# Attention block with int4 weights: each engine's order from one list schedule over the whole program, in place of three

## Chip, cores and metric

One core of one Trainium2 chip runs the kernel. The metric is the device time of one execution in microseconds (us), the median of several runs.

## What is computed

A block of 1024 tokens with 512 channels: a layer norm scaled and shifted by a modulation, attention with 32 query heads in 8 key/value groups (head size 128, causal softmax, rotary positions), and a feed-forward layer with a dense 512x512 product, a router and two of eight low-rank experts. The attention's weights are int4 codes with a scale for each 128 input rows.

```python
sa, ca, ga, sb, cb, gb = the six rows of (_silu(L0_c) @ L0_wmod)
ga = (2 * (ga >= 0) - 1) * jnp.maximum(jnp.abs(ga), 0.25)   # gb the same
h = _layernorm(x) * (1 + ca) + sa
q, k, v = [_dequant_matmul(h, qw, scales) for each of q, k, v]
q, k = rope(q), rope(k)
attn = softmax(where(causal, q @ k.T / sqrt(128), min))
x = x + ga * _dequant_matmul(attn @ v, qw_o, scales_o)
h = _layernorm(x) * (1 + cb) + sb
x = x + gb * (h @ W_base.T + b_base + top-2 LoRA experts of h)
```

## The kernel before

Everything stays in SBUF between the first loads and the last store. Products are in float32: each operand is split in a high and a low part, and a product is three matmuls (high by high, low by high, high by low: `product`, lines 1229 to 1231; the scores have their own, lines 1297, 1298 and 1301, with the mask on line 1300).

The work is cut into **tasks**, each of one engine. For each of the eight key/value groups:

- **project j.kt** (PE, line 1269, four matmuls): input block kt = 0..3 of projection j, where j = 0 is the key, 1 to 4 are the queries, 5 is the value. It writes one of two PSUM slots. **first_part j** (ACT, line 887) scales the first block into a ring of three SBUF buffers; **combine j.kt** (DVE, line 1058) adds blocks 1 to 3. The ring's third buffer is the tile `w_f`, the others are `proj_f`. A slot is free for the second task behind it when its reader has ended; the projections and then the scores take the two slots by turns.
- **rotate j.c** (DVE, line 1071), **swap** (ACT), **rot_sum** (POOL, lines 752 and 754), **rot_high** (ACT, line 827) and **rot_low** (POOL, line 746): the rotary positions, in two halves c, and the split.
- **turn_v** (PE), **v_high** (ACT), **v_low** (DVE, line 1076): the value projection, turned and split.
- For query tiles t in the order 7, 0, 6, 1, 5, 2, 4, 3: **scores t.h** (PE), **max** (DVE, line 1097), **exp** (ACT, line 900), **inverse** (DVE, line 1082), **norm** (POOL, line 783); then for each key block kb **turn t.kb** (PE, line 1310: probabilities turned into one of two PSUM banks), **high** (ACT, line 827, `pt_hi`), **low** (DVE, line 1102, `pt_lo`), **values t.kb** (PE, line 1229 on). A tile ends with **ctx_high** (ACT), **ctx_low** (DVE, line 1107), **output t** (PE, 12 matmuls, also line 1229 on) and **add t** (DVE, line 1088), which adds the share of the group to `acc`. `ctx_ps` and `out_ps`, which values and output write, are single PSUM banks.
- **codes**, **scale_o**, **high_o**, **low_o**: the int4 weights of projections and output, made ready.

The opening also has the layer norm, the columns of the modulation (**mod_columns**, DVE, lines 1020 and 1023), its rows (PE) and the two **gates** made from them (**gate 0** and **gate 1**, DVE, lines 1035 to 1038). The closing has the second layer norm (among it **affine**, ACT, line 840, four instructions, and **h_high**, ACT, line 827), the router, the experts and the dense product.

Each engine executes its list `orders[engine]` from front to back, and waits inside a task on semaphores of the tasks that it depends on. The lists come from list schedules that run while the program is built, on estimated costs: at each step the engine that can start first takes, among its tasks whose predecessors are done, the one with the longest way of costs to the end plus a number per kind (`favour`); PE first chooses between filling work (scores, projections) and the rest, so that the one is not more than `lead` behind the other. Before, there are three schedules: `single_orders(opening_tasks())`, one lap from `lap_orders()` that is repeated seven times, and `single_orders(closing_tasks())`. The projections of group g+1 and its tile 7's scores (the early tasks) lie in lap g. The three lists are put one behind the other:

```python
orders = {engine: [(0, *task) for task in opening[engine]]
          + [(lap + ahead, kind, a, b) for lap in range(LAST) for kind, a, b, ahead in lap_order[engine]]
          + [(LAST, *task) for task in closing[engine]] for engine in ("pe", "act", "dve", "pool")}
```

## Time and profile before

| | us |
|---|---|
| median of 3 runs | 1098.43 (1098.39 to 1098.88) |
| the profiled execution | 1099.04 |
| its span in the profile | 1097.2 |
| start of scores 7.0 of groups 0, 2, 3, 7 (end of the opening; laps; start of the last group) | 94.50, 206.68, 325.28, 918.46 |
| end of the last matmul | 1091.3 |
| TensorE's mean granted clock | 0.98 |

The time is that of one launch on the core; the span is the part of it from the first to the last instruction that the profile has. The stretches in the table are cut where PE starts the first score product of a group, since this is the same place in each lap.

### The profile page before, as it was taken

What the parts mean: (1) busy time and instruction counts of PE and PEld (TensorE: products, weight loads), DVE (VectorE), ACT (ScalarE), POOL (GpSimd) and SP (SyncE); (2) the same over time, 40 slices, a digit from 0 to 9 for tenths busy, and PEclk for the clock granted to TensorE, in tenths of its full rate; (3) what the DMA queues carried; (4) which work ended last, traced back from release to release, by engine and by line L of the source; (5) the groups of instructions that cost most, each with busy time, mean ns of one, the idle gap of its engine ahead of it and who ended that gap; (6) DMA issues with size and microseconds to landing.
All of it is one profiled execution on the core that took longest, in us unless ns stands there. A gap on an engine that the chain in (4) does not pass through costs nothing.

```text
span 1097.2 us, 15239 instructions
## 1 busy us (share of the span) xinstructions
PE 1027.6 (94%) x5292; PEld 817.2 (74%) x5292; DVE 838.0 (76%) x1252; ACT 657.7 (60%) x1300; POOL 659.7 (60%) x636
## 2 busy tenths in 40 slices
PE   2667999999999999999999999999999999999887
PEld 1434888788778887788778877888778877787665
DVE  7797769877896779686987789677968698677545
ACT  3625756756675757575666667575757576565610
POOL 2487456935594539655693559453965479456850
PEclk9978999999999999999999999999999999999989
DMA  5501110021001100021002100110011101311002
GB/s 196 220 1 39 54 44 1 1 77 59 0 1 59 50 28 1 25 69 44 1 1 78 59 1 1 58 60 18 1 30 63 44 1 39 92 35 49 21 1 77
DMA packets 21436, 46.59 MB, mean 42 GB/s; under 512 B 3560, under 2 KB 3824, under 8 KB 20848
## 3 DMA queue, kind: packets, MB, share of 16 engines
q1 hardware_dynamic: 21360, 45.63, 12.7%
q8 instruction: 42, 0.69, 0.3%
q14 instruction: 34, 0.28, 0.1%
HBM read 43.52 MB, written 2.10 MB: 42 GB/s over the span
## 4 chain that ended last, share of the span: by engine, by line
PE 83%; DVE 11%; issue 3%; ACT 2%; POOL 1%; DMA 0%; DVEq 0%; SPq 0%; ACTq 0%; POOLq 0%
PE bank L1269 14%; PE bank L1229 12%; PE bank L1230 12%; PE bank L1231 12%; PE bank L1310 11%; PE bank L1301 7%; PE bank L1297 6%; PE bank L1298 6%; PE bank L1300 2%; DVE proj_f L1058 2%; DVE prob L1020 1%; DVE prob L1071 1%; DVE w_f L1058 1%; DVE prob L1000 1%; DVE ctx_lo L1107 1%
## 5 line engine op out<-in xcount | busy, mean ns | idle before, releaser
L783 POOL TENSOR_SCALAR prob<-prob,inv_sum 128x1024 f32<-128x1024 f32 (+7 forms) x256 | 195.0, 771 | 232.4 <-DVE inv_sum L1082 230.5
L827 ACT ACTIVATE pt_hi<-bank 128x512 fp32r<-128x512 f32 x288 | 171.5, 598 | 155.4 <-PE bank L1310 103.4
L1102 DVE TENSOR_TENSOR pt_lo<-bank,pt_hi 128x512 fp32r<-128x512 f32 x288 | 196.9, 684 | 54.3 <-ACT pt_hi L827 53.3
L900 ACT ACTIVATE prob<-bank,neg_max 128x1024 f32<-128x1024 f32 (+7 forms) x256 | 188.3, 740 | 81.5 <-DVE neg_max L1097 80.7
L1097 DVE TENSOR_REDUCE neg_max<-bank 128x1 f32<-128x1024 f32 (+5 forms) x192 | 183.4, 955 | 62.1 <-PE bank L1301 60.5
L1310 PE MATMUL bank<-ident,prob 128*128 128x128 f32 x1152 | 172.6, 273 | 1.8 <-DVE pt_lo L1102 1.8
L1310 PEld LDWEIGHTS bank<-ident,prob 128*128 128x128 f32 x1152 | 141.6, 141 | 31.0 <-DVE pt_lo L1102 3.4
L1269 PE MATMUL bank<-h_hi,w_hi 128*128 128x512 f32 x384 | 135.1, 434 | 21.8 <-DVE proj_f L1058 11.7
L1301 PE MATMUL bank<-k_hi,q_lo 128*128 128x512 f32 (+5 forms) x384 | 152.2, 396 | 0.0
L1297 PE MATMUL bank<-k_hi,q_hi 128*128 128x512 f32 (+5 forms) x384 | 138.9, 362 | 4.0 <-ACT prob L900 3.8
L752 POOL TENSOR_TENSOR proj_f<-proj_f,cos_s 128x512 f32<-128x512 f32 x64 | 91.7, 1433 | 75.7 <-ACT rot_b L827 75.7
L1058 DVE SCALAR_TENSOR_TENSOR proj_f<-bank,scales,proj_f 128x1024 f32<-128x1024 f32 x96 | 123.7, 1288 | 14.3 <-PE bank L1269 10.7
L1298 PE MATMUL bank<-k_lo,q_hi 128*128 128x512 f32 (+5 forms) x384 | 132.3, 345 | 0.0
L1269 PE MATMUL bank<-h_lo,w_hi 128*128 128x512 f32 x384 | 124.6, 407 | 0.0
L1229 PE MATMUL bank<-pt_hi,v_hi 128*128 128x512 f32 x288 | 123.2, 428 | 0.2
L1230 PE MATMUL bank<-pt_lo,v_hi 128*128 128x512 f32 x288 | 113.8, 395 | 0.0
L1231 PE MATMUL bank<-pt_hi,v_lo 128*128 128x512 f32 x288 | 113.6, 394 | 0.0
L1229 PE MATMUL bank<-wo_hi,ctx_hi 128*128 128x512 f32 x256 | 104.7, 409 | 5.5 <-DVE ctx_lo L1107 5.5
L1269 PEld LDWEIGHTS bank<-h_hi,w_hi 128*128 128x128 f32 x384 | 66.4, 195 | 50.1 <-DVE proj_f L1058 20.4
L1230 PE MATMUL bank<-wo_lo,ctx_hi 128*128 128x512 f32 x256 | 101.4, 396 | 0.0
L1231 PE MATMUL bank<-wo_hi,ctx_lo 128*128 128x512 f32 x256 | 101.2, 395 | 0.0
L754 POOL TENSOR_TENSOR proj_f<-proj_f,rot_b 128x512 f32<-128x512 f32 x64 | 88.2, 1378 | 5.0
(140 smaller groups left out, 1902.3 us busy)
## 6 DMA issues: line engine op xcount, KB each, us to landing
w_int<-in_qkv_w SPq DMA_DIRECT2D x32, 384.0 KB, 3.0
w_int<-in_o_w SPq DMA_DIRECT2D x32, 256.0 KB, 2.6
w_f<-in_o_s SPq DMA_DIRECT2D x32, 256.0 KB, 3.6
prob<-in_hid SPq DMA_DIRECT2D x4, 512.0 KB, 10.6
acc<-in_mod_t SPq DMA_DIRECT2D x2, 1024.0 KB, 8.4
acc<-in_wmod SPq DMA_DIRECT2D x1, 2048.0 KB, 10.4
prob<-in_mod_t SPq DMA_DIRECT2D x2, 1024.0 KB, 7.8
out_x<-acc SPq DMA_DIRECT2D x8, 256.0 KB, 2.1
```

Of the source, the lines that this page charges most:

```text
L783: ins = pool.tensor_scalar(probs(t, g), probs(t, g), inv_sum[:, u:u + 1], 1.0, ALU.mult, ALU.mult)
L900: ins = act.activation(probs(t, h + i), ps, ACT.Exp, bias=neg_max[:, u:u + 1], scale=1.0, accum_out=row_sum[:, u:u + 1])
L1097: dve.tensor_reduce(neg_max[:, u:u + heads(t)], src, AX.X, ALU.max, negate=True).then_inc(max_done, 1)
L1102: dve.tensor_tensor(pt_lo[:, u, :], pt_ps[u][:, :], f32(pt_hi[:, u, :]), ALU.subtract).then_inc(pt_lo_done, 1)
L1229: pe.matmul(dst, left[0], right[0], start=start, stop=False)
L1230: pe.matmul(dst, left[0], right[1], start=False, stop=False)
L1231: return pe.matmul(dst, left[1], right[0], start=False, stop=stop)
L1269: mm = pe.matmul(slot_of("project", j, kt)[:, c * CH:(c + 1) * CH], w_hi[:, kt, j * HD:(j + 1) * HD], h[:, kt, c * CH:(c + 1) * CH], start ...
L1297: pe.matmul(dst, qh, k_hi[:, c:e], start=True, stop=False)
L1298: pe.matmul(dst, qh, k_lo[:, c:e], start=False, stop=False)
L1301: mm = pe.matmul(dst, ql, k_hi[:, c:e], start=False, stop=True)
L1310: mm = pe.transpose(pt_ps[u][:, h * P:(h + 1) * P], probs(t, h, kb * P, (kb + 1) * P), ident[:, :])
```

## The change

All eight groups, the opening and the closing stand in one table (`program_tasks`), and one call of the list schedule makes the order of each engine (`program_orders`). The number per kind of task comes from a table, with a second one for group 0 and a third for group 7 added to it. A few estimated costs are different, and a signal between engines counts by the pair of engines. The code that issues instructions, its waits, and the set of tasks on each engine are the same; only their order differs. Lines of the build are one higher.

```diff
-SIGNAL, LOAD = 0.1, 5.0
+LOAD = 5.0
...
-            work.add("pe", 0.87, "project", j, kt, [slot_reader(SLOTS.index(("project", j, kt))), ("codes", kt, 0, 0)])
-        work.add("act", 0.95, "first_part", j, 0, [("project", j, 0, 0), ("scales", 0, 0, 0), room])
+            work.add("pe", 0.95, "project", j, kt, [slot_reader(SLOTS.index(("project", j, kt))), ("codes", kt, 0, 0)])
+        work.add("act", 1.0, "first_part", j, 0, [("project", j, 0, 0), ("scales", 0, 0, 0), room])
...
-        work.add("dve", 0.65, "rotate", j, c, [("combine", j, KT - 1, 0), ("swap", j - 1, c, 0) if j else ("turn", ORDER[0], ORDER[0], 1)])
+        work.add("dve", 0.95, "rotate", j, c, [("combine", j, KT - 1, 0), ("swap", j - 1, c, 0) if j else ("turn", ORDER[0], ORDER[0], 1)])
...
-CLOSING_FAVOUR = {"normed": -36, "turn_h": -10, "dense": -14, "final": -14, "ctx_high": 14, "add": 8, "affine": 6, "exp": -6,
-                  "high": -6, "output": -4, "values": -4, "inverse": -4, "low": -2, "max": 2}
...
+LEAD = 37.7
+FAVOUR = {"add": -4.1, "combine": 22.9, "ctx_low": 12.6, "exp": -8.4, "first_part": -10.9, "high": -7.8, "high_o":
...
+def signal(producer, consumer):
+
+    if producer == "pe":
+        return 0.2 if consumer != "pe" else 0.0
+    return 0.23 if consumer == "pe" else 0.12
...
-        opening, lap_order = single_orders(opening_tasks(), 40.0), lap_orders()
-        closing = single_orders(closing_tasks(), 36.0, CLOSING_FAVOUR)
...
+        orders, _ = program_orders()
```

What this does to the order at three places (rows give line, operation, tiles and shape; `x2` is two in a row):

DVE at the end of the opening, before: combines (`proj_f<-bank` and `w_f<-bank`), gate 1 (the four rows with `gates`), rotates (`prob<-proj_f`), the first max (`neg_max<-bank`) next behind these rows.

```order
L1058 SCALAR_TENSOR_TENSOR proj_f<-bank,scales,proj_f 128x1024
L1035 TENSOR_SCALAR gates<-bank 128x512
L1036 TENSOR_SCALAR gates<-gates 128x512
L1037 TENSOR_TENSOR prob<-bank,gates 128x512
L1038 SCALAR_TENSOR_TENSOR gates<-prob,gates 128x512
L1071 TENSOR_TENSOR prob<-proj_f,sin_s 128x512
L1058 SCALAR_TENSOR_TENSOR proj_f<-bank,scales,proj_f 128x1024
L1071 TENSOR_TENSOR prob<-proj_f,sin_s 128x512
L1058 SCALAR_TENSOR_TENSOR proj_f<-bank,scales,proj_f 128x1024 x2
L1071 TENSOR_TENSOR prob<-proj_f,sin_s 128x512 x2
L1058 SCALAR_TENSOR_TENSOR w_f<-bank,scales,w_f 128x1024 x3
```

Here gate 1 stands ahead of ten combines and rotates, and the last two rotates of the projections stand in a row.

The same engine and place after, up to the second max, with the same names.

```order
L1059 SCALAR_TENSOR_TENSOR w_f<-bank,scales,w_f 128x1024
L1072 TENSOR_TENSOR prob<-proj_f,sin_s 128x512
L1059 SCALAR_TENSOR_TENSOR w_f<-bank,scales,w_f 128x1024
L1072 TENSOR_TENSOR prob<-proj_f,sin_s 128x512
L1059 SCALAR_TENSOR_TENSOR w_f<-bank,scales,w_f 128x1024
L1098 TENSOR_REDUCE neg_max<-bank 128x1
L1036 TENSOR_SCALAR gates<-bank 128x512
L1037 TENSOR_SCALAR gates<-gates 128x512
L1038 TENSOR_TENSOR prob<-bank,gates 128x512
L1039 SCALAR_TENSOR_TENSOR gates<-prob,gates 128x512
L1098 TENSOR_REDUCE neg_max<-bank 128x1
```

Gate 1 has moved from the middle of the combines to between the maxima of scores 7.0 and 7.1, and the last two rotates have a combine between them.

DVE at the end of a lap's projections, before: `w_f<-bank` are the combines of projection 5, `prob<-proj_f` the rotates of projection 4, `pt_lo` low, `acc<-bank` add.

```order
L1088 TENSOR_TENSOR acc<-bank,acc 128x512
L1058 SCALAR_TENSOR_TENSOR proj_f<-bank,scales,proj_f 128x1024 x2
L1102 TENSOR_TENSOR pt_lo<-bank,pt_hi 128x512
L1071 TENSOR_TENSOR prob<-proj_f,sin_s 128x512 x2
L1058 SCALAR_TENSOR_TENSOR w_f<-bank,scales,w_f 128x1024 x2
L1102 TENSOR_TENSOR pt_lo<-bank,pt_hi 128x512
L1058 SCALAR_TENSOR_TENSOR w_f<-bank,scales,w_f 128x1024
L1097 TENSOR_REDUCE neg_max<-bank 128x1
L1102 TENSOR_TENSOR pt_lo<-bank,pt_hi 128x512
L1097 TENSOR_REDUCE neg_max<-bank 128x1
```

Here both rotates stand ahead of combine 5.1, and between combines 4.2 and 4.3 (`x2`) and them there is one low.

The same engine and place after, with the same names.

```order
L1089 TENSOR_TENSOR acc<-bank,acc 128x512
L1059 SCALAR_TENSOR_TENSOR proj_f<-bank,scales,proj_f 128x1024 x2
L1072 TENSOR_TENSOR prob<-proj_f,sin_s 128x512
L1103 TENSOR_TENSOR pt_lo<-bank,pt_hi 128x512
L1059 SCALAR_TENSOR_TENSOR w_f<-bank,scales,w_f 128x1024
L1072 TENSOR_TENSOR prob<-proj_f,sin_s 128x512
L1059 SCALAR_TENSOR_TENSOR w_f<-bank,scales,w_f 128x1024
L1103 TENSOR_TENSOR pt_lo<-bank,pt_hi 128x512
L1059 SCALAR_TENSOR_TENSOR w_f<-bank,scales,w_f 128x1024
L1103 TENSOR_TENSOR pt_lo<-bank,pt_hi 128x512
```

The rotates now stand on either side of combine 5.1; add, that of tile 2 here where it was tile 5's, stands ahead of combine 4.2 in both.

ACT in the last group, from ctx_high of tile 4 to ctx_high of tile 3, before: `pt_hi` is high, `w_int<-bank,mod_col` affine of the second layer norm, `h_hi` its h_high, `w_hi<-w_f` the high part of a block of the dense weights, `k_hi<-prob` the high part of the experts' second factor.

```order
L827 ACTIVATE ctx_hi<-bank 128x512
L840 ACTIVATE w_int<-bank,mod_col 128x128 x4
L827 ACTIVATE w_hi<-w_f 128x768
L840 ACTIVATE w_int<-bank,mod_col 128x128 x4
L827 ACTIVATE h_hi<-w_int 128x4x128
L827 ACTIVATE pt_hi<-bank 128x512
L827 ACTIVATE h_hi<-w_int 128x4x128
L827 ACTIVATE pt_hi<-bank 128x512
L827 ACTIVATE k_hi<-prob 128x512
L827 ACTIVATE pt_hi<-bank 128x512
L827 ACTIVATE ctx_hi<-bank 128x512
```

Two affines, an h_high and the weights stand here between ctx_high of tile 4, the first row, and tile 3's second high, the first `pt_hi`.

The same engine after, from before tile 3's first high (the second of `x2`).

```order
L828 ACTIVATE k_hi<-prob 128x512
L828 ACTIVATE pt_hi<-bank 128x512 x2
L828 ACTIVATE ctx_hi<-bank 128x512
L828 ACTIVATE pt_hi<-bank 128x512
L841 ACTIVATE w_int<-bank,mod_col 128x128 x4
L828 ACTIVATE h_hi<-w_int 128x4x128
L828 ACTIVATE pt_hi<-bank 128x512 x2
L828 ACTIVATE ctx_hi<-bank 128x512
```

Between ctx_high of tile 4 and tile 3's second high nothing is left; one affine and one h_high stand behind that high, and the rest has moved ahead of these rows.

## Rows read from the trace of the kernel before

**Rows 1.** The page: busy time, and the chain that ended last.
```profile
PE 1027.6 (94%) x5292; PEld 817.2 (74%) x5292; DVE 838.0 (76%) x1252; ACT 657.7 (60%) x1300; POOL 659.7 (60%) x636
...
PE 83%; DVE 11%; issue 3%; ACT 2%; POOL 1%; DMA 0%; DVEq 0%; SPq 0%; ACTq 0%; POOLq 0%
```

**Rows 2.** Busy time by stretch; its head line names the columns.
```profile
core 0: us, PE busy (x) PEld busy (x) DVE busy (x) ACT busy (x) POOL busy (x), PEclk, DMA share, GB/s
36.58:94.50 57.92, 42.22 (x112) 25.55 (x112) 52.29 (x53) 23.87 (x34) 38.85 (x26) 0.82 0.14 59
...
206.68:325.28 118.60, 117.67 (x631) 95.26 (x630) 93.58 (x136) 76.86 (x151) 73.86 (x71) 1.00 0.10 32
918.46:1035.28 116.82, 111.05 (x618) 89.14 (x616) 80.45 (x137) 70.85 (x157) 73.81 (x80) 1.00 0.18 55
1035.28:1091.50 56.22, 51.55 (x208) 38.10 (x208) 26.52 (x67) 10.79 (x23) 20.42 (x19) 0.91 0.05 19
```

**Rows 3.** Timeline of DVE in the opening: start us, us, instruction.
```profile
79.62 0.68 DVE L1035 TENSOR_SCALAR gates<-bank 128x512 f32<-128x512 f32 x1
...
83.38 0.69 DVE L1071 TENSOR_TENSOR prob<-proj_f,sin_s 128x512 f32<-128x512 f32 x1
...
88.48 3.39 DVE L1071 TENSOR_TENSOR prob<-proj_f,sin_s 128x512 f32<-128x512 f32 x2
...
96.33 1.23 DVE L1097 TENSOR_REDUCE neg_max<-bank 128x1 f32<-128x1024 f32 x1 [0.49 <-PE bank L1301]
```

**Rows 4.** Timeline of PE behind the opening; brackets: idle before, releaser.
```profile
103.21 0.47 PE L1297 MATMUL bank<-k_hi,q_hi 128*128 128x512 f32 x1 [2.58 <-ACT prob L900]
...
108.24 0.47 PE L1297 MATMUL bank<-k_hi,q_hi 128*128 128x128 f32 x1 [1.11 <-ACT prob L900]
```

**Rows 5.** Timeline of POOL at the same place.
```profile
101.79 1.28 POOL L746 TENSOR_TENSOR q_lo<-proj_f,q_hi 128x512 fp32r<-128x512 f32 x1
```

**Rows 6.** The chain of waits through one lap's projections: start us, us, what.
```profile
297.61 0.94 PE bank L1269 x4
298.55 0.44 PE bank L1310 x4
...
302.22 0.24 PE bank L1230
...
306.38 1.19 PE bank L1269 x4
...
311.26 1.13 PE bank L1269 x4
```

**Rows 7.** Timeline of DVE at the end of those projections.
```profile
318.23 1.28 DVE L1058 SCALAR_TENSOR_TENSOR proj_f<-bank,scales,proj_f 128x1024 f32<-128x1024 f32 x1 [0.34 <-PE bank L1269]
...
320.03 2.62 DVE L1071 TENSOR_TENSOR prob<-proj_f,sin_s 128x512 f32<-128x512 f32 x2
322.57 2.66 DVE L1058 SCALAR_TENSOR_TENSOR w_f<-bank,scales,w_f 128x1024 f32<-128x1024 f32 x2
```

**Rows 8.** Waits of PE in the lap: us in total, times, longest.
```profile
PE bank L1229 <- DVE ctx_lo L1107: 0.5, 1, 0.5
```

**Rows 9.** DVE by line in the lap: busy, mean ns, idle before.
```profile
L1102 DVE TENSOR_TENSOR pt_lo<-bank,pt_hi 128x512 fp32r<-128x512 f32 x37 | 25.3, 684 | 6.3 <-ACT pt_hi L827 6.2
...
L1071 DVE TENSOR_TENSOR prob<-proj_f,sin_s 128x512 f32<-128x512 f32 x8 | 8.1, 1032 | 0.1
...
L1088 DVE TENSOR_TENSOR acc<-bank,acc 128x512 f32<-128x512 f32 x8 | 5.5, 687 | 5.6 <-PE bank L1231 5.6
```

**Rows 10.** Waits of PE in the last group.
```profile
PE bank L1229 <- DVE ctx_lo L1107: 2.3, 3, 1.4
```

**Rows 11.** Timeline of ACT in the last group.
```profile
1023.48 1.51 ACT L840 ACTIVATE w_int<-bank,mod_col 128x128 f32<-128x128 f32 x4
1024.85 0.87 ACT L827 ACTIVATE w_hi<-w_f 128x768 fp32r<-128x768 f32 x1
...
1027.47 0.65 ACT L827 ACTIVATE pt_hi<-bank 128x512 fp32r<-128x512 f32 x1
```

More of the change, by code:

```diff
@@ L151 @@
             "high_ffn": "high_o", "low_ffn": "low_o"}
-SIGNAL, LOAD = 0.1, 5.0
-def early(task):
-    return task[0] in EARLY or (task[0] in ("scores", "max", "exp", "inverse", "norm") and task[1] == ORDER[0])
+LOAD = 5.0
 DEPTH = (4, 2)
@@ L203, in opening_tasks @@
-    work.add("pool", 3.5, "zero", 0, 0, [("mod_rows", 1, 0, 0)])
-    work["exp", ORDER[0], 0][2].append(("mod_columns", 3, 0, 0))
-    return work
-def closing_tasks():
-    work = Tasks()
-    for task, (engine, cost, names, release) in group_tasks().items():
-        if not early(task):
-            work[task] = (engine, cost, [x for x in names if not x[3] and not early(x[:3])], release)
+        also(0, ("project", 0, kt), ("h_low", ST - 1, 0))
+    also(0, ("exp", ORDER[0], 0), ("mod_columns", 3, 0))
@@ L251, in closing_tasks @@
[L251 to L261 removed]
+        table.add("pe", 2.6, "dense", t, 0, [("h_low", t, 1, 0), ("low_ffn", KT - 1, 0, 0), free])
@@ new lines, in program_tasks @@
+        table.add("pe", 0.65, "experts", t, 0, [("dense", t, 0, 0), ("lora_low", t // 4, 0, 0), ("b_low", 0, 0, 0)])
+        table.add("dve", 0.62, "gated", t, 0, [("experts", t, 0, 0)])
+        table.add("dve", 0.62, "final", t, 0, [("gated", t, 0, 0), ("bias", t, 0, 0)])
+    more(LAST, table)
+    return work
+LAST = NKV - 1
+LEAD = 37.7
+FAVOUR = {"add": -4.1, "combine": 22.9, "ctx_low": 12.6, "exp": -8.4, "first_part": -10.9, "high": -7.8, "high_o":
+          2.3, "inverse": 1, "low_o": -2.2, "max": 17.1, "norm": 0.9, "output": -11.9, "project": 4, "rot_high":
+          -18.6, "rot_sum": -0.3, "rotate": 1.7, "swap": -0.4, "turn": 1.9, "turn_v": -0.2, "v_low": -2.8, "values":
+          1.5}
@@ new lines @@
+FIRST_FAVOUR = {"add": -16.2, "aggregate": 5, "constants": 19.7, "ctx_high": 26.9, "deviation": -16.9, "first_part":
+                0.4, "h_low": -0.9, "high": 7.1, "high_o": 0.2, "inverse": -23.6, "low": 2.4, "low_o": 10.3, "max":
+                -5, "mod_columns": -11.4, "mod_rows": -3.3, "norm": -5.6, "output": 7, "project": -13.8, "scales":
+                -15.6, "scores": -4.2, "silu_exp": 13.6, "stats": 0.5, "swap": 0.6, "turn_h": 1.3, "turn_v": 6.9,
+                "v_high": -9.8, "values": -0.2, "variance": 17, "zero": 0.3}
@@ new lines @@
+LAST_FAVOUR = {"add": -4.4, "affine": -6.8, "aggregate": 8.5, "b_high": -5.8, "bias": 11.1, "bias_gate": 1.8, "codes":
+               1.2, "ctx_high": 4.3, "ctx_low": -22.6, "deviation": 14.7, "exp": 0.9, "experts": 0.5, "final": -3.6,
+               "gated": 16.6, "h_high": 3.4, "h_low": 5.2, "high": 7.8, "high_o": 5.6, "inverse": -8.2, "logits_copy":
+               -9, "logits_turn": 4.2, "lora": 2.5, "lora_low": -15, "lora_mix": -5.9, "low": -0.2, "low_ffn": -13.1,
+               "mix_add": 0.1, "mix_gate": 14, "mix_turn": 1.4, "norm": -10.7, "normed": -7.7, "output": 10.5,
+               "rot_high": 2.4, "rot_low": -9, "rot_sum": 1, "rotate": -2.6, "router": -8, "scale_o": -17.4, "scales":
+               5.5, "scores": 8.9, "spread_copy": -25.9, "stats": -7.2, "swap": 2.5, "top": -12.7, "top_in": -1.1,
+               "turn_h": -8.1, "turn_v": 1.5, "v_high": 3.1, "v_low": -5.6}
@@ L281, in list_schedule @@
     for x in reversed(forth):
[L282 to L284 removed]
+        way[x] = work[x][1] + max((way[y] + signal(work[x][0], work[y][0]) for y in followers[x]), default=0)
+    filling, others = ("scores", "project"), ("turn", "turn_v", "values", "output")
     total, done = {True: 1e-9, False: 1e-9}, {True: 0.0, False: 0.0}
[L286 removed]
+    free = {}
     for x in items:
[L288 to L294 removed]
+        engine, cost = work[x][0:2]
+        free[engine] = 0.0
+        if x[1] in filling + others:
+            total[x[1] in filling] += cost
+    ready = {engine: {} for engine in free}
+    for x in items:
+        if not waits_for[x]:
+            ready[work[x][0]][x] = work[x][3]
+    ended, orders = {}, {engine: [] for engine in free}
     for _ in items:
@@ L377, in single_orders @@
-def single_orders(work, lead, favour=None):
-    after = {(0, task): {(0, x[:3]) for x in names} for task, (_e, _c, names, _r) in work.items()}
-    for sequence in in_sequence(work):
-        for last, task in zip(sequence, sequence[1:]):
-            after[0, task].add((0, last))
-    orders = list_schedule(work, after, lambda _x: 0, lead, favour or {})
-    return {engine: [task for _g, task in order] for (engine, _lap), order in orders.items()}
+        for before, task in zip(sequence, sequence[1:]):
+            after[task].add(before)
```

222 lines of the change are left out of this document (103 added, 119 removed).

## Prediction

> **What bounds the kernel now.** I read the page first, for the reader to see which engine the end hangs on: PE is busy 1027.6 us, 94% of the span, and the chain that ended last runs through PE for 83% and through DVE for 11% [rows 1]. The same instructions are issued after the change, so only two things can be won: time in which PE stands, and time in which a matmul on the path is slowed or waits. The stretches show where PE stands [rows 2]. In the projections of the opening (36.58 to 94.50) PE works 42.22 of 57.92 us while DVE works 52.29, so DVE bounds them. In a lap PE works 117.67 of 118.60 us: there are no large gaps to close. In the last group it works 111.05 of 116.82, so 5.77 are open, and in what follows 51.55 of 56.22. TensorE's granted clock is 1.00 in laps and last group, the higher of its two levels, and 0.82 on the mean in the opening.
>
> Then I read the timelines at the three places, to see which instruction is late. In the opening the first max starts at 96.33, 1.83 after the scores that it reads began at 94.50, and DVE comes to it without a gap of any size: gate 1 starts at 79.62, the rotate behind it at 83.38, so the gate holds DVE for 3.76 us on the path to the last combine and to scores 7.0 [rows 3]. In the lap I followed the chain: most projections give 0.94 us there, but one gives 1.19 and one 1.13, and these are two of a handful that start late for a slot that DVE has not read out [rows 6]. At the end of the lap's projections the chain leaves PE altogether: from 318.23 to 325.23 DVE runs without a break through a combine, a low, two rotates (2.62) and two combines (2.66), and scores 7.0 start at 325.28, on the second's heels [rows 7]. One wait of PE of any size is left in the lap, an output that waits 0.5 us for ctx_low [rows 8]. In the last group three waits for ctx_low come to 2.3 us [rows 10], and ACT has from 1023.48 to 1027.47 affines, weights and h_high ahead of a high of tile 3 that the lows, and so values and output, hang on [rows 11].
>
> **The opening.** Gate 1 goes from the middle of the combines to behind the first max. It leaves the path to scores 7.0: 3.76 us less [rows 3]. What is queued behind it now is the second max, then v_low and two maxima. The max 7.0 ends 3.06 us after scores 7.0 begin (1.83 plus 1.23), the gate adds 3.76, max 7.1 adds 1.23: it ends 8.05 after, and the exp behind it frees the slot of scores 7.3. Before, these began at 103.21, 8.71 after scores 7.0, with an idle of 2.58 ahead [rows 4]. The page's releaser there is an exp, but the last to end is rot_low 4.1 on POOL, at 101.79 plus 1.28 [rows 5], and that stood behind a norm. The change puts it ahead of the norm, but the gate holds the slot as long: an exp behind 8.05 comes at most some tenths later than 8.71. So the wait of 2.58 stays, with another cause. Behind it, PE now has scores 6.0 and 6.1 to do where it waited 1.11 us at 108.24 [rows 4]; I count that as won. Against it stand the rotates. One costs 0.69 where POOL was idle (83.38), but two in a row beside POOL cost 3.39, 1.70 each [rows 3]. Set between combines, the ones that were cheap can fall beside POOL's sums: two of them at 1.01 more, 2.02 lost. The last two, 1.70 each already, stay. Sum 3.76 + 1.11 - 2.02 = 2.85 won, as **2.8**. Bounds: all three waits gone, 3.76 + 1.11 + 2.58 = 7.4 won; the gate's time back behind the max and the rotates dear, 3.76 - 3.76 + 0 - 2.02, so 2 lost.
>
> Here a rule bears on the price of a rotate. The row shows 0.69 beside an idle POOL and 1.70 beside a busy one [rows 3]. The Trainium skill says that a DVE instruction with two SBUF inputs contends with a GpSimd instruction that reads SBUF, and that the other one fully blocks until the first has ended (SBUF — State Buffer, section Who interferes with whom); a rotate has two such inputs, a combine and a low read PSUM. By that rule the dear price falls due wherever a rotate meets POOL's sums, also in laps; it is a rival below.
>
> **A lap.** The output that waits for ctx_low has more work of PE between the last low and itself (the first scores stand there), so its 0.5 goes [rows 8]. The two late projections [rows 6] are combines' slots: now a turn or a values step more lies between a combine's projection and the one that reuses its slot, each 0.44 (a turn) or 0.72 (three matmuls of 0.24) [rows 6]. The delays 1.19 - 0.94 = 0.25 and 1.13 - 0.94 = 0.19 go. At the end of the projections both sides move. Before, PE has between projection 4.3's end and scores 7.0 four projections, three turns and two values: 4 x 0.94 + 3 x 0.44 + 2 x 0.72 = 6.52 us of work, in 7.05 us (318.23 to 325.28), so 0.53 are lost to DVE [rows 6, 7]. After, there is a values step more, 7.24. But projection 4.3 follows 4.2 at once, so combine 4.3 waits for combine 4.2: 1.28 - 0.94 = 0.34 later, and DVE's 7.00 become 7.34, and 0.05 behind it scores 7.0: 0.15 lost, 0.38 won. If the two rotates, now apart, cost 1.70 each [rows 3] and not 1.31 as in the pair of 2.62 [rows 7], 0.78 comes on top and the place loses 0.40. Between the two ends I take 0. So 0.5 + 0.25 + 0.19 = 0.94 in each of the seven laps that have projections: **6.6**. Bounds: 0, if each stall finds its successor at the next slot, and 0.94 + 0.38 = 1.32, that is 9.2. What moves besides, lows and maxima between scores, is hidden: PE is busy without a gap there, and DVE with 93.58 of 118.60 has room [rows 2]. If that cover goes, the next late thing is a max, whose exp frees a score slot.
>
> **The last group.** Between ctx_high of tile 4 and tile 3's second high ACT loses what stood there: among it one affine (1.51) and the weights (0.87) wholly [rows 11], while the other affine and its h_high move behind that high, where they delay the next. So tile 3's lows come 1.51 + 0.87 = 2.38 earlier. Of the 2.3 for ctx_low [rows 10] I count half, 1.15, since ctx_low of the other tiles also waits for values that come no earlier. Sum 3.53, as **3.5**. Bounds: 0, if the affines that went ahead delay earlier highs as much, and 5.77, all of PE's idle time there [rows 2]. Behind the last output the order is nearly as before, and PE's 4.7 us of idle there [rows 2] hang on the layer norm's and router's own chain; I count nothing, with a microsecond to either side.
>
> **Sum.** 2.8 + 6.6 + 3.5 = 12.9 from the profiled execution's 1099.04: **1086.1**. That execution is 0.6 above the median of the runs; the forecast takes no account of that, the range does.
>
> **Rivals.**
>
> 1. The lap's stalls only move. For it: DVE's chain through combines is the bound where the projections lie, and a slot's reader that comes as late as before delays the next user instead. Against: the projections now lie among more turns and values. Then 1099.04 - 2.8 - 3.5 = 1092.7.
> 2. The rotates are dear everywhere. By the rows, two rotates apart from each other each meet POOL and cost 1.70, 0.78 more for the pair [rows 3, 7], at the end of each lap's projections: 7 x 0.78 = 5.5, so 1091.6. For it: POOL's sums come behind each rotate's swap, so the second, set later, runs beside the first one's sum. Against: the mean of eight rotates in a lap is 1.03 [rows 9], so many run free. By the rule of the Trainium skill named above this is what would happen where POOL reads SBUF then; the mean shows that often it doesn't.
> 3. Slower: DVE stands at the head of its queue. In the lap add comes directly ahead of a combine at four places (three before), and add waits for its output: DVE already loses 5.6 us in a lap at add [rows 9]. The projection behind that output ends 0.94 after it [rows 6]; add takes 0.69, so the combine is on time by 0.25. But if a low and another (0.68 each) stand between them late, it comes 0.68 + 0.68 + 0.69 - 0.94 = 1.11 late, and slot by slot the delay is handed on. At 28 places it decides from 12.9 / 28 = 0.46 each; at half the places with 1.11 it takes 15.5, and the time is 1101.6. Against: the lows stand ahead of add, and are there before the output ends.
> 4. The change does not do what its words say: the lists would be as before where it counts. The order shows that they are not, at each of the three places, so I give it nothing.
>
> **How the numbers follow.** The forecast has 0.63, and its own range is 1081 to 1091: 1.5 for each unknown term below and above, somewhat more for opening and last group. Rival 1 has 0.17, rival 2 0.13, rival 3 0.07. The range of 8 in 10 reaches to **1078** (opening 7.4 and laps 9.2, with the last group's 3.5: 1078.9) and to **1096** (rivals 1 or 2, with half of the opening gone too). A measurement of this kernel can tell 0.2%, 2.2 us, from no change. Of rivals 1 and 2 a fifth, and a little of the forecast, would end between 1096 and 1101: same 0.07. Slower is rival 3 less what stays inside: 0.06. Faster 0.87.
>
> **What would show it.** Right: scores 7.0 of group 0 begin near 92.8 (94.50 - 3.76 + 2.02) and gate 1 stands behind a max in DVE's timeline; laps from 118.60 to about 117.7, with projections at 0.94 where 1.19 and 1.13 stood, and no wait for ctx_low; the last group near 113.3, with PE busy as before. Wrong: laps of 118.5 and new projections over 1.1 (rival 1); rotates with a mean near 1.7 in the lap (rival 2); DVE's idle ahead of add over 5.6 and combines that end late behind it (rival 3); or an opening that ends early and gives it back at scores 7.3.

## The result, and the profile after

The median is 1081.77 us (1080.99 to 1083.12, four runs) against 1098.66 of the kernel before beside it (1098.39 to 1099.03): a ratio of 0.9847, 95% interval 0.983 to 0.9864. That is 16.9 us faster, where 12.9 were forecast; the range of 1078 to 1096 held it. The profiled execution took 1081.05, with a span of 1079.3, so 18.0 under the profiled one of before.

The page of the changed kernel, the busy line and the chain's shares, which answer to [rows 1]:

```profile
PE 1015.0 (94%) x5292; PEld 812.9 (75%) x5292; DVE 846.6 (78%) x1252; ACT 654.7 (61%) x1300; POOL 650.0 (60%) x636
...
PE 73%; DVE 12%; POOL 5%; ACT 4%; issue 4%; DMA 1%; SPq 0%; DVEq 0%; ACTq 0%; POOLq 0%
```

PE's busy time fell by 12.6 us, though it issues the same matmuls: most of what went shows as busy time and not as idle time. The stretches show where. They are cut at the same instructions as in [rows 2], but the last group ends here with its last output: opening's projections, one lap, last group to the end of its last output, and from there to the last matmul. The columns are as there.

```profile
35.18:86.31 51.13, 39.63 (x113) 23.80 (x113) 46.16 (x49) 22.81 (x32) 37.80 (x25) 0.90 0.20 80
201.60:319.26 117.66, 116.83 (x628) 95.16 (x628) 95.72 (x136) 76.29 (x151) 72.45 (x71) 1.00 0.11 32
908.15:1027.56 119.41, 112.34 (x609) 90.92 (x610) 80.89 (x136) 71.58 (x158) 79.17 (x84) 0.97 0.17 54
1027.56:1073.42 45.86, 44.06 (x196) 33.56 (x194) 21.13 (x65) 9.54 (x20) 12.06 (x11) 1.00 0.06 23
```

The same last two stretches of the kernel before:

```profile
918.46:1038.35 119.89, 114.12 (x631) 91.61 (x630) 81.90 (x138) 72.10 (x159) 76.88 (x82) 1.00 0.17 54
1038.35:1091.50 53.15, 48.48 (x197) 35.62 (x194) 25.07 (x66) 9.54 (x20) 17.36 (x16) 0.90 0.05 20
```

The start of scores 7.0 does not stand for the same amount of work in both kernels. Ahead of it the new order has one output, one values step and one turn more of the group before (output 2, where the old order has output 5 as its last), 19 matmuls in all. In a lap, what comes in at one end goes out at the other. But the stretch up to scores 7.0 of group 1 has this work more, and the last group has it less. The counts of PE show it, from scores 7.0 of group 0 to those of group 1, first before and then after:

```profile
94.50:206.68 112.18, 107.94 (x558) 87.08 (x559) 86.81 (x125) 72.44 (x143) 72.58 (x70) 0.95 0.11 34
86.31:201.60 115.29, 109.22 (x578) 87.91 (x578) 94.20 (x132) 74.73 (x147) 75.91 (x73) 0.99 0.10 33
```

At 0.44 for the turn and 0.24 for each of the 15 other matmuls [rows 6] this work is 4.0 us, an estimate. The column "at equal work" moves it back.

| stretch | before | after | won | at equal work | forecast |
|---|---|---|---|---|---|
| start to scores 7.0 of group 1 | 206.68 | 201.60 | 5.1 | 9.1 | 2.8 and one lap's 0.94 |
| six laps | 711.78 | 706.55 | 5.2 | 5.2 | 5.6 |
| last group to the end of its last output | 119.89 | 119.41 | 0.5 | -3.5 | 3.5 |
| from there to the last matmul | 53.15 | 45.86 | 7.3 | 7.3 | 0 |

So the laps came as forecast, the opening won more than twice its forecast, the last group lost where it should have won, and the tail, which was counted at nothing, won 7.3. The sum came out near because these errors offset one another. The experiments went for the last group and the tail first.

**The last group.** Among PE's waits from scores 7.0 on, one is new (us in total, times, longest):

```profile
PE bank L1230 <- DVE pt_lo L1103: 4.8, 4, 4.0
```

A values step (line 1230 after the change) waits 4.04 us for low. ACT's timeline at the place (start us, us, instruction, idle before and its releaser):

```profile
1001.60 0.87 ACT L828 ACTIVATE w_hi<-w_f 128x768 fp32r<-128x768 f32 x1
1008.06 0.63 ACT L828 ACTIVATE k_hi<-prob 128x512 fp32r<-128x512 f32 x1 [5.59 <-DMA prob<-in_spread_t]
1008.59 1.06 ACT L828 ACTIVATE pt_hi<-bank 128x512 fp32r<-128x512 f32 x2
```

And the last of the four loads that it waits for, among the issues of SP (the engine that issues these loads):

```profile
1005.42 0.38 SPq L692 DMA_DIRECT2D prob<-in_spread_t  x1
```

Low 4.4 waits for high 4.4, and that stands on ACT behind the high part of the experts' second factor (`k_hi<-prob`, b_high), which waits 5.59 us for a load that SP issues only at 1005.42. In the new order b_high stands ahead of two highs; before, it stood ahead of tile 3's last one. The rows of the order in the change's section show it ahead of the highs; the prediction read them for the affines alone.

**The tail.** Before, PE waited 2.9 us for the router's choice (which two experts each token takes) there, and its granted clock was lower behind that wait:

```profile
PE bank L1403 <- DVE prob L1192: 2.9, 1, 2.9
```

The stretches of that wait and of what follows it:

```profile
1050.00:1060.00 10.00, 7.13 (x36) 5.32 (x35) 7.96 (x23) 2.36 (x6) 6.54 (x6) 0.99 0.00 0
1060.00:1070.00 10.00, 8.54 (x20) 5.17 (x19) 1.38 (x2) 2.04 (x4) 0.00 (x0) 0.50 0.01 2
```

At 1060 to 1070 the granted clock is 0.50, the lower level, and the second router product takes 5.45 us in place of 3.01. After, at the same place of the program:

```profile
1039.00:1049.00 10.00, 8.61 (x41) 5.86 (x39) 4.32 (x24) 3.55 (x8) 1.96 (x2) 1.00 0.00 0
1049.00:1059.00 10.00, 9.94 (x45) 8.02 (x46) 6.90 (x26) 1.45 (x3) 0.00 (x0) 1.00 0.08 29
```

The wait is gone and the clock is 1.00. The column that differs in the first row of each pair is POOL's: 6.54 of 10 us before, 1.96 after. The router's choice is a row of small instructions on DVE (128x32), and four of them show what POOL does to it. Before:

```profile
1051.86 0.96 DVE L1176 TENSOR_TENSOR prob<-prob,small 128x32 f32<-128x32 f32 x1
...
1053.07 0.99 DVE L1181 TENSOR_TENSOR prob<-prob,small 128x32 f32<-128x32 f32 x1
1054.09 1.23 DVE L1182 TENSOR_TENSOR prob<-prob 128x32 f32<-128x32 f32 x1
...
1056.47 1.29 DVE L1182 TENSOR_TENSOR prob<-prob 128x32 f32<-128x32 f32 x1
```

After:

```profile
1041.04 0.19 DVE L1177 TENSOR_TENSOR prob<-prob,small 128x32 f32<-128x32 f32 x1
...
1041.48 0.19 DVE L1182 TENSOR_TENSOR prob<-prob,small 128x32 f32<-128x32 f32 x1
1041.71 0.19 DVE L1183 TENSOR_TENSOR prob<-prob 128x32 f32<-128x32 f32 x1
...
1043.05 0.19 DVE L1183 TENSOR_TENSOR prob<-prob 128x32 f32<-128x32 f32 x1
```

The same four take 4.47 us before and 0.76 after. Each has two inputs in SBUF. Before, POOL's bias rows (nine instructions of some 1.3 us, the gate's product and the sums) ran beside the first three, and one of POOL's h_low beside the fourth:

```profile
1048.81 6.46 POOL L735 TENSOR_TENSOR acc<-acc,prob 128x512 f32<-128x512 f32 x5
1056.44 1.27 POOL L746 TENSOR_TENSOR h_lo<-w_int,h_hi 128x512 fp32r<-128x512 f32 x1 [1.17 <-ACT h_hi L827]
```

The slow four end at 1052.82, 1054.06, 1055.32 and 1057.76. The last three of POOL's five rows end at 1052.69, 1053.98 and 1055.27, if the five are of one length (an estimate from the first line), and its h_low ends at 1057.71. So each of the four lasts until POOL's instruction has ended. The change spreads the bias rows between the second layer norm's steps, so that POOL is done before the choice begins. The Trainium skill's rule that a DVE instruction with two SBUF inputs contends with a GpSimd (POOL) instruction that reads SBUF (SBUF — State Buffer, section Who interferes with whom), cited in the prediction for the rotates, has this case in it, and these rows agree with it. The prediction did not follow it there.

### The profile page after: what moved, and what is told of

It reads as the page before. It is cut to its first block, busy times and chain, and to the rows that moved or that the text cites. A ratio compares the mean times of both kernels' runs of the same rounds, so it can differ in the third digit from the quotient of the medians.

```text
span 1079.3 us, 15240 instructions
## 1 busy us (share of the span) xinstructions
PE 1015.0 (94%) x5292; PEld 812.9 (75%) x5292; DVE 846.6 (78%) x1252; ACT 654.7 (61%) x1300; POOL 650.0 (60%) x636
## 3 DMA queue, kind: packets, MB, share of 16 engines
q1 hardware_dynamic: 21360, 45.63, 12.9%
## 4 chain that ended last, share of the span: by engine, by line
PE 73%; DVE 12%; POOL 5%; ACT 4%; issue 4%; DMA 1%; SPq 0%; DVEq 0%; ACTq 0%; POOLq 0%
PE bank L1230 11%; PE bank L1231 11%; PE bank L1232 11%; PE bank L1311 9%; PE bank L1270 9%; PE bank L1302 7%; PE bank L1298 6%; PE bank L1299 6%; DVE w_f L1059 3%; DVE proj_f L1059 3%; DVE prob L1072 2%; POOL proj_f L755 2%; POOL proj_f L753 2%; PE bank L1301 2%; DVE prob L1021 2%
## 5 line engine op out<-in xcount | busy, mean ns | idle before, releaser
L784 POOL TENSOR_SCALAR prob<-prob,inv_sum 128x1024 f32<-128x1024 f32 (+7 forms) x256 | 189.9, 749 | 241.2 <-DVE inv_sum L1083 239.2
L1311 PE MATMUL bank<-ident,prob 128*128 128x128 f32 x1152 | 168.2, 273 | 0.4 <-DVE pt_lo L1103 0.4
L1270 PE MATMUL bank<-h_hi,w_hi 128*128 128x512 f32 x384 | 130.5, 422 | 16.9 <-DVE proj_f L1059 6.4
L753 POOL TENSOR_TENSOR proj_f<-proj_f,cos_s 128x512 f32<-128x512 f32 x64 | 84.0, 1313 | 95.4 <-ACT rot_b L828 95.4
L1230 PE MATMUL bank<-pt_hi,v_hi 128*128 128x512 f32 x288 | 126.9, 441 | 4.9 <-DVE pt_lo L1103 4.8
L1270 PEld LDWEIGHTS bank<-h_hi,w_hi 128*128 128x128 f32 x384 | 68.1, 193 | 41.8 <-DVE proj_f L1059 14.2
L1298 PEld LDWEIGHTS bank<-k_hi,q_hi 128*128 128x128 f32 x384 | 73.0, 190 | 21.2 <-DVE w_f L1059 10.2
```

The source lines that it names most:

```text
L784: ins = pool.tensor_scalar(probs(t, g), probs(t, g), inv_sum[:, u:u + 1], 1.0, ALU.mult, ALU.mult)
L1230: pe.matmul(dst, left[0], right[0], start=start, stop=False)
L1270: mm = pe.matmul(slot_of("project", j, kt)[:, c * CH:(c + 1) * CH], w_hi[:, kt, j * HD:(j + 1) * HD], h[:, kt, c * CH:(c + 1) * CH], start ...
L1298: pe.matmul(dst, qh, k_hi[:, c:e], start=True, stop=False)
L1311: mm = pe.transpose(pt_ps[u][:, h * P:(h + 1) * P], probs(t, h, kb * P, (kb + 1) * P), ident[:, :])
```

## Experiments

Each starts from the changed kernel unless it says otherwise; an edit moves tasks in `orders` and nothing else. `move(engine, task, ahead_of)` takes a task out of its place and puts it ahead of another. Line numbers of these kernels are 8 to 16 higher than those of the kernel that they start from. Times are single executions but in experiment 9; beside them the kernel before took 1097.9 to 1099.9.

**1. b_high late.**

```diff
+        move("act", (LAST, "b_high", 0, 0), (LAST, "high", 3, 3))
+        move("pool", (LAST, "b_low", 0, 0), (LAST, "h_low", 2, 1))
```

> The changed kernel, with the split of the experts' second factor (b_high on ACT, b_low on POOL) put where it stood before, ahead of tile 3's last high. Theory: it stood at the head of ACT's queue and waited 5.6 us for a load, and the highs, lows and values step 4.4 behind it waited with it. Then the 4.04 us of idle ahead of values 4.4 go, the granted clock stays 1.00 through the last output, which takes 3.07 us in place of 4.62, and the last group from its scores 7.0 to the end of its last output falls from 119.41 to about 113.5; the time to about 1075.5. Rival: PE would stand there for tile 3's own chain of lows and values anyway; then the last group loses under 1.5 us.

Measured: the last group takes 113.84, its wait ahead of values 4.4 is 0.33, and the clock is 1.00 through it.

```profile
910.82:1024.66 113.84, 109.69 (x607) 88.26 (x607) 81.57 (x136) 71.53 (x158) 77.02 (x83) 1.00 0.18 57
```

The group is 5.57 shorter: 3.71 less of waiting, and 1.54 because the last output takes 3.08 in place of 4.62. The first part is the load's, and the theory holds there. The second is the clock's, and that the wait brought it is not shown: in experiment 9, with this order of the group and no such wait, the output took 4.62 again, and in experiments 2 and 5a, with the wait, 3.07 and 3.06. Against the kernel before, the group is 6.05 shorter, but 4.0 of that is the work that its stretch no longer holds: 2.0 are won. The time, 1079.80, shows only part of that: the opening and the tail of this execution, whose order is the same as after's, were slower. From 88 to 108 us, a stretch of the opening in which both execute one order:

```profile
88.00:108.00 20.00, 14.76 (x76) 11.14 (x76) 15.93 (x26) 12.99 (x29) 15.58 (x16) 0.91 0.24 81
```

The same of this experiment:

```profile
88.00:108.00 20.00, 15.15 (x57) 11.50 (x57) 14.50 (x23) 10.33 (x23) 15.14 (x15) 0.67 0.26 81
```

The granted clock is 0.91 on the mean in one and 0.67 in the other. Five executions of this opening (after, and experiments 1, 2, 4 and 7) put scores 7.0 of group 1 at 166.4 to 169.4 us after the first projection, mean 168.1; with before's opening, which has 4.0 of work less up to there, it was 170.1 and, in experiment 3, 169.6. What one execution says of the opening is uncertain by some 3 us, and of the tail by 1.6 (45.86 in the profiled execution of after, 45.83 in 8a, 47.4 to 47.5 in seven others with this tail's order, by the clock of the second router product).

**2. The bias rows late.**

```diff
+        for task in [("bias_gate", 0, 0), *(("bias", t, 0) for t in (7, 0, 6, 1, 5, 2, 4, 3))]:
+            move("pool", (LAST, *task), (LAST, "h_low", 3, 1))
+        move("pool", (LAST, "variance", 3, 1), (LAST, "bias", 0, 0))
+        move("pool", (LAST, "deviation", 3, 1), (LAST, "bias", 6, 0))
```

> The changed kernel, with POOL's bias rows (nine instructions of 1.3 us) put back behind the last mix_add, as before. Theory: the small instructions of the router's choice on DVE, which read two tiles of SBUF, are held up by POOL, four of them take about 1.0 to 1.3 us and not 0.19, the turn of the mix on PE comes about 3 us later, and the granted clock falls for some 10 us behind it. Then the stretch from the end of the last output to the end of PE goes from 45.86 to 51 to 53 us and the time to about 1087. Rival: the gain of the tail comes from the order on PE (lora ahead of logits and dense); then it stays within 1 us of 45.86.

Measured: 1086.25, and the tail takes 51.66. PE's wait for the choice and the instructions that were short are back, and the clock falls behind them:

```profile
PE bank L1415 <- DVE prob L1204: 3.1, 1, 3.1
```

The four instructions in DVE's timeline:

```profile
1041.31 0.99 DVE L1193 TENSOR_TENSOR prob<-prob,small 128x32 f32<-128x32 f32 x1
1042.34 1.21 DVE L1194 TENSOR_TENSOR prob<-prob 128x32 f32<-128x32 f32 x1
...
1043.80 0.99 DVE L1196 TENSOR_TENSOR prob<-prob,small 128x32 f32<-128x32 f32 x1
...
1045.28 1.06 DVE L1193 TENSOR_TENSOR prob<-prob,small 128x32 f32<-128x32 f32 x1
```

The stretch behind the wait:

```profile
1048.00:1058.00 10.00, 8.00 (x22) 5.11 (x23) 1.82 (x6) 2.40 (x4) 0.00 (x0) 0.66 0.01 2
```

So POOL's rows cost 4.2 us against the tails of 47.45 of the other executions, 5.8 against after's own 45.86.

**3. The bias rows early in the kernel before.**

```diff
 # the kernel before
+        move("pool", (LAST, "bias_gate", 0, 0), (LAST, "variance", 4, 1))
+        move("pool", (LAST, "bias", 7, 0), (LAST, "variance", 4, 1))
+        move("pool", (LAST, "bias", 0, 0), (LAST, "deviation", 4, 1))
+        move("pool", (LAST, "bias", 6, 0), (LAST, "h_low", 2, 1))
+        move("pool", (LAST, "bias", 1, 0), (LAST, "h_low", 4, 1))
+        move("pool", (LAST, "bias", 5, 0), (LAST, "variance", 3, 1))
+        move("pool", (LAST, "bias", 2, 0), (LAST, "deviation", 3, 1))
```

> The kernel before, with POOL's bias rows alone spread ahead, between the second layer norm's steps, as the change has them. Theory: POOL's reads beside the router's choice on DVE cost the tail its 7; then the choice takes 5.3 us on DVE in place of 8.8, the wait of 2.87 ahead of the mix's turn is gone, and from the end of the last output to the end of PE it takes 46 to 49 us in place of 53.15; the group ahead of it may lose 1 or 2, since POOL has little room there. Rival: the order of lora, logits and dense on PE made the gain; then the tail stays over 51.

Measured: the tail takes 46.24 in place of 53.15, with PE's and DVE's order of before. The last group takes 122.90, 3.0 more: its last output falls into a stretch of low clock (0.62 in the row below) and takes 5.5 us in place of 3.1. So of the tail's 6.9 some 3.9 are left in the time, which is 1094.53. The order on POOL alone makes the tail's gain; the rival, PE's order there, is out.

```profile
1032.00:1041.05 9.05, 6.96 (x19) 4.74 (x20) 3.88 (x7) 2.62 (x6) 8.74 (x9) 0.62 0.01 2
```

**4. ACT's jam back**, on top of experiment 1.

```diff
+        for task in (("affine", 1, 1), ("high_ffn", 3, 0), ("affine", 5, 1), ("h_high", 1, 1)):
+            move("act", (LAST, *task), (LAST, "high", 3, 1))
+        move("act", (LAST, "h_high", 5, 1), (LAST, "high", 3, 2))
+        move("pool", (LAST, "h_low", 1, 1), (LAST, "variance", 4, 1))
+        move("pool", (LAST, "h_low", 5, 1), (LAST, "deviation", 4, 1))
+        move("pool", (LAST, "low_ffn", 3, 0), (LAST, "mix_gate", 4, 0))
+        move("pe", (LAST, "turn_h", 1, 1), (LAST, "values", 4, 3))
```

> The changed kernel with b_high late (the first experiment), and ACT's order around tile 3's highs put back as before the change: affine 1, the last dense weights, affine 5 and h_high 1 between ctx_high 4 and high 3.1, h_high 5 behind high 3.1; on POOL h_low 1 and 5 and low_ffn 3 that wait for them as late as before. Theory of the prediction: this jam of 3.99 us ahead of high 3.1 was what the last group lost, net 3.5; then its length goes from 113.84 (first experiment) to about 117.4, with waits for lows and ctx_low back ahead of turn 3.3 and the outputs. Rival: the group is shorter because its scores and other waits for ctx_low went; then it stays under 115.

Measured: the group takes 116.64 and not 113.84, with the jam as in [rows 11] (high 3.1 begins 4.0 us after the first affine). But of these 2.8 us, 1.5 are the last output's, which takes 4.60 in place of 3.08 at a lower clock, as it does in experiment 9 without the jam. Up to the last output the group takes, in experiment 1 and here:

```profile
910.82:1021.58 110.76, 106.61 (x595) 86.08 (x595) 80.13 (x135) 69.39 (x153) 73.94 (x80) 1.00 0.19 58
909.45:1021.49 112.04, 106.66 (x596) 85.93 (x596) 79.00 (x135) 69.23 (x153) 72.02 (x77) 1.00 0.18 57
```

So the jam is worth 1.3 us, where the prediction's term said 3.5; experiment 9, without the jam, takes 110.79 there. That the jam brings the output's 1.5 as well is not shown. By the total the rival (under 115) is out; without the output's 1.5 the group would take 115.1, so this does not decide against it. The time is 1081.82.

**5. Gate 1 back, and gate 1 later.**

```diff
+        move("dve", (0, "gate", 1, 0), (0, "combine", 4, 1))     # 5a
+        move("dve", (0, "gate", 1, 0), (0, "max", 6, 0))         # 5b
```

> The changed kernel, with gate 1 put back on DVE from between the first two maxima to ahead of combine 4.1. Theory of the prediction: the gate's time leaves the path for good; then scores 7.0 of group 0 come 3.5 us later, and scores 7.0 of group 1 come later by about the same, 3 to 3.8. Rival: the gate only changed its place on the path, since scores 7.3 wait for the max behind it; then scores 7.0 of group 0 come 3.5 later, scores 7.3 of group 0 and scores 7.0 of group 1 under 1.2 later.

> The changed kernel, with gate 1 moved from between maxima 7.0 and 7.1 to ahead of max 6.0 on DVE. Theory: the gate is still on the path, through max 7.1 and its exp to scores 7.3; then scores 7.3 of group 0, which began 8.8 to 10.0 us after scores 7.0 in four executions of the same order, begin 7.0 to 8.0 after, their idle of 2.14 is gone, and scores 7.0 of group 1 begin 166 us or less after the first projection (166.4 to 169.4 in those four, by the granted clock). Rival: the wait then belongs to POOL's rot_low 4.1 or the next max, as in the kernel before; then scores 7.3 stay near 9 and nothing is won.

Measured: 1085.61 and 1086.03. With the gate back, scores 7.0 of group 0 begin 54.29 us after the first projection (51.0 to 52.8 in the five executions above, 50.0 to 51.0 in 8a, 8b and 9, whose order is the same up to there), and scores 7.0 of group 1 at 169.89, where the five have 166.4 to 169.4. Against the five's means (51.97 and 168.07) that is 2.3 us at the first place, beyond the spread, and 1.8 at the second, within it or nearly. One execution cannot say whether the gate left the path for its whole 3.5 or in part. With the gate later, scores 7.3 still wait, here for POOL:

```profile
96.59 0.47 PE L1306 MATMUL bank<-k_hi,q_hi 128*128 128x512 f32 x1 [0.78 <-POOL q_lo L755]
```

and scores 7.0 of group 1 come at 170.54. Nothing is won, as the rival said. But that moving the gate handed the wait to POOL's rot_low 4.1 is not shown, since experiment 1, with the gate where the change puts it, has the same wait there, and scores 7.3 as late, 10.45 us after scores 7.0 in both (the expectation's 8.8 to 10.0 leaves it out):

```profile
96.91 0.47 PE L1307 MATMUL bank<-k_hi,q_hi 128*128 128x512 f32 x1 [0.80 <-POOL q_lo L756]
```

The wait of 2.14 in after is that of one execution.

**6. Rotates 2.0 and 2.1 back.**

```diff
+        move("dve", (0, "rotate", 2, 0), (0, "mod_columns", 2, 0))
+        move("dve", (0, "rotate", 2, 1), (0, "mod_columns", 2, 0))
```

> The changed kernel, with rotates 2.0 and 2.1 put back ahead of the third set of modulation columns, as before, where POOL is at the sums of projection 1. Theory: a rotate that meets POOL's reads costs about 1.6 to 1.7 us, one beside POOL's memset or its idle time 0.68; then the two cost 3.1 to 3.4 in place of 1.36, and projection 4.0 and scores 7.0 of group 0 begin 1.5 to 2 us later than in the changed kernel. Rival: what DVE loses there was its slack, since the columns behind it meet less of POOL; then scores 7.0 begin within 0.7 of 51.0 to 52.8 us after the first projection.

Measured: 1083.83. The two rotates take 3.20 us (1.36 after), but scores 7.0 begin 51.86 after the first projection, within the spread of after's order. The modulation's columns, which also read two tiles, may meet less of POOL then: eight of them take 11.46 us and not 12.36, but executions of after's order have 11.3 to 14.2 there, so this shows nothing. Their two small additions take 1.28 and not 2.21, which is the same 2.21 in every execution of after's order. So the 1.8 that the rotates lose does not reach scores 7.0, as the rival said; where DVE gets it back is shown for 0.9.

**7. The last output back**, in each lap.

```diff
+        for g in range(NKV - 1):
+            move("pe", (g, "output", 3, 0), (g + 1, "scores", 0, 0))
```

> The changed kernel, with the last output of each group but the last put back ahead of scores 0.0 of the next one on PE. Theory of the prediction: without that cover the output waits for ctx_low, 0.5 us or a little more in each lap, and the laps go from 117.67 to 118.2 or more; the time rises by about 3.5. Rival: what the output doesn't wait, the scores behind it wait elsewhere; then the laps stay at 117.67 within 0.15.

Measured: laps of 119.33, 1.66 more, and 1095.30. PE's waits in one lap:

```profile
PE bank L1239 <- DVE ctx_lo L1117: 0.5, 1, 0.5
PE bank L1307 <- ACT prob L910: 0.5, 1, 0.5
```

The output waits for ctx_low as forecast, but scores 6.0 also wait, for the exp of scores 0.0: in the changed kernel the output stands between two scores of tile 0 and covers both waits. In the new order the cover is worth three times the term. The old order needs it less: it has two turns ahead of scores 6.0, where the new one has them behind, and its lap is 118.60 with the output in this place.

**8. Rotates 4.0 and 4.1: the pair back, and the second later**, in groups 1 to 7.

```diff
+            move("dve", (g, "rotate", 4, 1), (g, "combine", 5, 1))                      # 8a
+            line.insert(line.index((g, "combine", 5, 3)) + 1, (g, "rotate", 4, 1))      # 8b, taken out before
```

> The changed kernel, with rotates 4.0 and 4.1 of groups 1 to 7 both ahead of combine 5.1, as before the change (a low between them). By the prediction this place is worth 0 in its middle, with 0.38 won to 0.40 lost as ends: laps from 117.27 to 118.07. If setting them apart is what won, projection 5.3 waits for combine 5.1 again, about 0.5 us, while scores 7.0 keep their 0.5: laps of 118.0 to 118.3. If the combine's slot of projection 5.3 has cover enough now, nothing changes: 117.6 to 117.8.

> The changed kernel, with rotate 4.1 of groups 1 to 7 moved from ahead of combine 5.2 to behind combine 5.3. Theory: scores 7.0 wait 0.5 us in each lap for combine 5.2, which the rotate delays; then the wait is gone, the laps fall from 117.67 to 117.0 to 117.3 and the time by 2.5 to 4.5. Rival: the rotated half comes too late for scores 7.3, through swap, sum and rot_low; then the wait only moves there and the laps stay at 117.67 or rise by up to 1.

Measured: 1080.42 and 1094.58. With the pair back the laps take 117.42, 0.25 less than after: setting the rotates apart lost. The waits of PE in a lap of after:

```profile
PE bank L1298 <- DVE w_f L1059: 0.5, 1, 0.5
PE bank L1270 <- DVE w_f L1059: 0.3, 1, 0.3
```

With the pair back:

```profile
PE bank L1279 <- DVE w_f L1068: 0.4, 1, 0.4
PE bank L1307 <- DVE w_f L1068: 0.2, 1, 0.2
```

Scores 7.0 (lines 1298 and 1307) wait 0.2 and not 0.5; projection 5.3 waits 0.1 more. With the rotate later the laps take 119.13 (one of them 120.68). The wait of scores 7.0 is gone, as the theory said, but a longer one stands in its place:

```profile
PE bank L1322 <- DVE pt_lo L1114: 2.0, 1, 2.0
```

It is not the rival's wait, that of scores 7.3 through swap, sum and rot_low. ACT stands with the swap at the head of its queue until the rotate has ended, and the high behind it, with its low and a turn, comes late:

```profile
323.13 0.63 ACT L883 ACTIVATE rot_b<-prob 64x512 f32<-64x512 f32 x1 [3.47 <-DVE prob L1083]
```

**9. Both edits that won**: experiment 1 and 8a.

> The changed kernel with two edits that won in a look each: b_high late (first experiment, last group from 119.41 to 113.84) and rotates 4.0 and 4.1 of groups 1 to 7 both ahead of combine 5.1 (laps from 117.67 to 117.42). If they add up, the time is 5.57 plus 7 times 0.25, 7.3 under the changed kernel's median of 1081.77: about 1074.5, with 1.5 to either side for the clock in the opening and the tail; last group 113.6, laps 117.42. If the opening's or the tail's clock takes it back, 1077 to 1080.

Measured: 1077.24 (1074.73 to 1078.30, five runs) against 1099.91 of the kernel before beside it, a ratio of 0.9792, interval 0.9774 to 0.9811; it lies below the changed kernel's 0.983 to 0.9864. So this version beats both. It misses 1074.5: in the profiled execution four laps take 117.45, but two take 118.2 and 118.5, and the last group 115.40, 1.54 of it by the last output's clock. In the two laps DVE stands 1.0 and 1.4 us with a scale_o at the head of its queue, whose load is late. The change has that order too, and its last lap, 118.23, has such a wait of 0.9:

```profile
809.34 0.69 DVE L1055 SCALAR_TENSOR_TENSOR w_f<-w_int,w_f 128x512 f32<-128x512 int32 x1 [1.38 <-DMA w_f<-in_o_s]
```

## Why the prediction was right, and where it was wrong

- **What bounds it.** Right for the laps and the opening. In the tail PE's 4.7 us of idle [rows 2] were put down to the layer norm's and router's own chain: 2.9 of them hung on POOL's neighbourhood.
- **Where the stretches are cut.** The forecast for the last group, 113.3 in place of 116.82, compares two stretches that do not hold the same work: 4.0 us of it moved ahead of the cut, and to the opening's side.
- **The opening, 2.8.** The measured gain is far larger. At equal work it is 9.1 in the profiled executions, lap 0 included. By the mean of the five executions (203.4 from the start to scores 7.0 of group 1) against the two with before's opening (206.4) it is 7.0. Some of it lies ahead of the projections, where the prediction did not look: from the landing of the first load on DVE to the first projection it takes 31.33 in both executions with before's opening and 30.6 in all eleven others, so 0.7 is won by the new order there (the landing itself scatters, 4.5 to 5.4 us with one and the same order). Nearly all of the rest, 5.8 on the mean, is won by the start of scores 7.0 of group 0 (57.9 and 57.6 after the first projection before, 51.97 on the mean after). The step that failed is the price of the rotates. Not 2.02 lost: they won, 7.94 us of rotates before and 6.40 after from rotate 2.0 on, since 2.0 and 2.1 went to where POOL is idle or fills a tile (its memset). That was not worth anything clear of the spread by itself (experiment 6). The gate's 3.76 may be too large: 1.8 to 2.3 by experiment 5, one execution. What else makes up the 5.8 is not shown by an experiment; DVE, which bounds this stretch, works 46.16 us in it, where it worked 52.29 [rows 2]. That scores 7.3 keep a wait was right: 2.14 after, 2.58 before.
- **The laps, 0.94 each.** Right in the sum, 118.60 to 117.66, and by luck in the parts, as far as they were tried. Without the output's cover (experiment 7) the lap is 119.33, 0.73 longer than before, so the rest of the new order loses there and the cover, worth 1.66 rather than 0.5, makes up for it. The end of the projections lost 0.25 where I took 0 between +0.38 and -0.40, and has the new wait of 0.5 at scores 7.0. The 0.25 and 0.19 were not tried by themselves, and stay open.
- **The last group, 3.5.** At equal work it lost 3.5. One step that failed is the bound "0, if the affines that went ahead delay earlier highs as much": what stood at the head of ACT's queue was not counted by what it waits for. b_high's wait for its load took some 4, and the last output's clock 1.5 more in this execution. The other is the size of the term: without the load's wait and at the same clock the group wins 2.0 at equal work (experiment 1), and the jam that the term prices is worth 1.3 of that (experiment 4). The 2.38 by which the lows come earlier was counted as if all of it were PE's.
- **The tail, "I count nothing, with a microsecond to either side".** Failed: 7.3 in the profiled execution, 5.7 by the seven others of its order, through POOL's order, which the prediction looked at only for rot_low 4.1.
- **The rivals.** 1 fell: laps won 0.94. 2 fell as stated: the mean of the eight rotates in a lap is 1.15 and not 1.70. Its direction was right, since the two set apart take 2.87 and, put back as a pair, 2.45 (experiment 8). 3, a head of the queue, named the mechanism that cost the most, but at the wrong place: ACT and a load, not DVE and add.
- **The number.** That 16.9 lies near 12.9 is luck. At equal work the opening and the tail won 5.4 and 7.3 more than forecast, the last group 7.0 and the laps 0.4 less.

## What to carry to other kernels

Read a reordered list by what each moved task waits for, loads above all: a task that waits at the head of a queue stops everything behind it, and its own length says nothing of the price. Before two stretches are compared, count the instructions in them: an order that moves work across the cut makes one part look better and another worse. Where DVE has many small instructions on the path, look at what the order puts on POOL beside them; an order changed on an engine with time to spare can be worth more than one on the engine that bounds. When a wait of PE is costed, look at the granted clock of the stretch behind it as well, and compare several executions before a difference is put down to an edit: 3 us of waiting in the tail came with 4 to 7 us of time, and one output took 3.1 or 4.6 us with and without the edit.

## What was not expected of the hardware

- Small two-input instructions of DVE (128x32) take 0.19 us alone and 0.96 to 1.29 beside POOL's work in the rows above. A rotate beside POOL's memset took 0.68, as another did with POOL idle, and one beside its sums 1.80:

```profile
66.41 0.68 DVE L1072 TENSOR_TENSOR prob<-w_f,sin_s 128x512 f32<-128x512 f32 x1
...
83.26 1.80 DVE L1072 TENSOR_TENSOR prob<-proj_f,sin_s 128x512 f32<-128x512 f32 x1
```

POOL's memset beside the first of the two:

```profile
65.74 3.52 POOL L744 MEMSET acc<- 128x4096 f32 x1 [2.25 <-PE bank L1374]
```

- The same order at the same place is granted different clocks from one execution to the next: 0.91 and 0.67 over 20 us of the opening, and with it up to 3 us of time. The last output took 4.62 us in after and in experiment 9, and 3.06 to 3.08 in 1, 2 and 5a; in after its stretch has a clock of 0.67:

```profile
1022.37:1027.56 5.19, 5.19 (x18) 4.02 (x19) 1.96 (x2) 2.13 (x5) 4.66 (x5) 0.67 0.00 0
```
